# A graph network kernel on one core: transfers of 125 and 127 partitions issued as 112 rows and the rest, and loads between stages issued beside other work

## The chip, the cores and the metric

The kernel runs on one core of a Trainium2 chip. The metric is the device time of one launch in microseconds (us), the median of several executions. A profiled execution gives a trace: for each engine what it did, how long, and what ended the idle time before it. The engines are TensorE (PE, with its weight loads as PEld), VectorE (DVE), ScalarE (ACT), GpSimd (POOL) and SyncE (SP). SP computes nothing: it issues transfers (DMA) to a queue, and 16 DMA engines carry them out. "SPq" and "PEq" in a row are the sequencers of those engines.

## The reference

The network has four layers over 3125 nodes of 256 features, in float32. Each layer has a graph part, a mixing part and an expert part. Cut to the chain of parts:

```python
x = x + _L0_gnn_ref(...)  + _L0_mix_ref(...)     # attention over edges; attention over all nodes, linear form
x = x + _L0_ffn_ref(...)                          # graph attention gives scores; top 2 of 4 experts
x = _L1_gnn_ref(x, edge_index, W, b); x = x + _L1_mix_ref(...); x = x + _L1_ffn_ref(...)
x = _L2_gnn_ref(...); ... _L2_ffn_ref(...)        # 8 experts, each node is routed to its experts' rows
x = _L3_gnn_ref(...); ... _L3_ffn_ref(...)
# a graph part, the kind that recurs:
score = (Q[dst] * K[src]).sum(-1) / sqrt(D)       # one score per edge and head
out = segment_sum(exp(score - max) * V[src], dst) / segment_sum(exp(score - max), dst)
```

The residual terms and activations differ by layer and are shortened here. There are two lists of edges: 100,000 edges (`main`) for the graph parts and 65,536 (`gat`) for the first expert part.

## The kernel before

**Layout.** The nodes lie in SBUF as T = 25 tiles of NP = 125 partitions, 256 features each, so a whole array is `X[0:NP, :, :]`: 125 partitions x 25 pieces of 1 KB, 3.2 MB (3125 KB). `table_rows(t)` views a DRAM table of 3125 rows in the same shape. Edges are read as 127 rows of 784 (`full` = 127, and a last row of 432), two numbers and two attributes each.

**Stages.** The program is a row of blocks (`nc.Block()`). In a block each engine has its own list of instructions; the engines meet at the end of each block, so a block lasts as long as its slowest engine, SP's issuing included. Helpers make one block each: `on_vector(name, steps, loads, stores)` (SP issues the loads, DVE waits for them and runs `steps`, SP issues the stores and waits for them), `project` (matrix products), `turn_rows` (transposes X into XT on PE), `tile_norm` (layer norm, on DVE), `fill` (memsets).

**Order.** The names of the tiles tell the stage:
- `x_in` loads X. `sort_edges` "em" loads the edge list, pads the slot table `main_slots` in DRAM and sorts the edges into slots with 784 scattering transfers of POOL; `DenseStart` (projections that need X) runs beside it on the other engines, in `vector(i)`, `sync(i)` for each step i. `sort_edges` "eg" does the same for the `gat` list, with `DenseMix` beside it, which at its end stores X to DRAM (`a_parked`).
- `load_queries` issues the load of `a_Q`; `edge_rows` "mr" reads the sorted slots (`net_mr_data`, pieces of 128 bytes), and derives the node of each slot (`mr_node`). `edge_pass` "ae" then gathers rows per edge with POOL and sums them on PE and DVE. It uses X's space as scratch, so X is loaded back in `a_fin`.
- `layer0_experts` (b): `inner.load` issues 16 loads of weights (4 MB) in a block of its own; `b_norm`, `b_turn`, `edge_rows` "br", `b_att` (stores `b_table`), `edge_pass` "be" with the experts' products beside it; then a block loads four parts of 3.2 MB (`b_Y`), and `b_join`, `b_fin`, `b_bias`, `b_n`, `b_up` follow on DVE.
- `layer1_graph` (c) stores `c_table` beside a sum on DVE, then gathers. `layer2_graph` (e) stores `e_table`. `layer2_experts` (f) loads the second weights `w2` (8 MB), `b1`, `ln` in a block, norms (`f_norm2`), scatters rows with 50 POOL transfers (`routed_rows`), then computes. `layer3_graph` (g) stores `g_table` (`g_st`), gathers in "ge", loads a part of the table back (`g_own`), joins (`g_join`). `layer3_tokens` (h) stores gates (`h_st`), and `x_out` stores the result.

**What sets the order.** SP is the only queue for these transfers, and its instructions run in the order written. Waits are on semaphores: each transfer adds 16 when it is done, and the waiting instruction names the sum, for example `dve.wait_ge(back, 16)` in `edge_rows`.

Of the kernel before, what the change touches and what calls it, by code (L numbers as in the profile page):

```python
# [106 lines left out]
def sort_edges(nc, edge, src, dst, attr, E, const, name, beside, inv_deg=None, clear=None):  # L107
# [11 lines left out]
    with Scope(nc, name) as k:  # L119
# [12 lines left out]
        with Scope(nc, name + "1") as j:  # L132
# [10 lines left out]
            with nc.Block() as block:  # L143
                @block.sync
                def _(sp):
                    sp.wait_ge(cleared, 2)
                    for to, of in ((dst_i, dst), (src_i, src)):
                        sp.dma_start(to[0:full, :], of[0:full * J].rearrange("(p j) -> p j", j=J)).then_inc(loaded, 16)
                        if rest:
                            sp.dma_start(to[full:full + 1, 0:rest], of[full * J:E].rearrange("(p j) -> p j", p=1)).then_inc(loaded, 16)  # L150
                    if at is not None:
                        sp.dma_start(at[0:full, :, :], attr[0:full * J, :].rearrange("(p j) c -> p j c", j=J)).then_inc(loaded, 16)
# [3 lines left out]
                    sp.dma_start(edge["slots"][0:room, :].rearrange("(p c) f -> p c f", p=NP), pad[0:NP, :, :]).then_inc(filled, 16)  # L156
# [257 lines left out]
def edge_rows(nc, edge, const, name):  # L414
# [7 lines left out]
    with Scope(nc, name) as j:  # L422
# [9 lines left out]
        with nc.Block() as block:  # L432
            @block.sync
            def _(sp):
                sp.wait_ge(padded, 1)
                sp.dma_start(data[0:NP, :, :, :].rearrange("p g s f -> p g (s f)"), edge["slots"][0:edge["room"], :].rearrange("(g p s) f -> p g (s f)", p=NP, s=SLOTS)).then_inc(back, 16)
# [28 lines left out]
            def _(dve):  # L465
# [14 lines left out]
                dve.wait_ge(back, 16)  # L480
# [21 lines left out]
def edge_pass(nc, edge, table, kind, H, dv, row_width, per_target, scores, acc, const, name, ring, more=(), lent=None, lent_whole=None, lent_top=None, tops=False, beside=None, inner=None):  # L502
# [17 lines left out]
    with Scope(nc, name) as k:  # L520
# [49 lines left out]
        with nc.Block() as block:  # L570
# [770 lines left out]
def turn_rows(nc, rows, turned, const, name, halves=2):  # L1341


    with Scope(nc, name) as k:
# [3 lines left out]
        with nc.Block() as block:  # L1348
            @block.tensor
# [382 lines left out]
def finish_heads(nc, acc, H, dv, out, name, eps=0.0, eps_rows=None, loads=()):  # L1732

    with Scope(nc, name) as k:
# [14 lines left out]
        on_vector(nc, name, steps, loads)  # L1749


def join_self(nc, acc, values, own, H, dv, slope, name):

    W = H * (dv + 1)
    with Scope(nc, name) as k:
# [21 lines left out]
        def join(dve):  # L1777
            for t in range(T):
# [143 lines left out]
class DenseStart:  # L1922
# [6 lines left out]
    def __init__(self, nc, k, I, X, const):  # L1929
# [1434 lines left out]
```

## Time and profile before

| what | value |
|---|---|
| time, median of 3 runs | 11683.26 us (11679.92 to 11689.5) |
| the profiled execution | 11694.54 us, its span 11692.8 us |
| busy: PE / DVE / POOL / ACT | 7449.8 / 6037.7 / 6028.0 / 2346.4 us |
| mean granted TensorE clock | 0.754 of full |
| moved by DMA | 903.72 MB, mean 77 GB/s |
| hardware queue (SP's) | 200,106 packets, 274.86 MB |

The span runs from the first to the last instruction. No engine is busy for more than 64% of it: the program is a chain of stages with different limits, so that what counts for a change is, stage by stage, which wait ends last there. The `[... <-...]` at the end of a row of the timeline is the idle time of that engine just ahead of it, and what ended it.

### The profile page before, as it was taken

The page shows a single profiled execution, that of the slowest core. Times are in us where ns is not written, and L with a number is a line of the kernel's source. Part 1 is how long each engine was busy: PE and PEld are TensorE (multiplying, and loading weights), DVE is VectorE, ACT ScalarE, POOL GpSimd, SP SyncE. Part 2 cuts the span into 40 slices and gives each one's busy share as a digit, 9 for nine tenths or more (in the row PEclk, how much of TensorE's full clock was granted, in tenths as well). Part 3 has the DMA queues.
Part 4 walks back from the last instruction along what each step waited for, and adds up shares of the span by engine and source line. Part 5 has one row for each costly group of instructions (what it writes and reads, how often), then busy time and mean ns, then how long its engine had stood idle before and what let it go on. Part 6 is the DMA issues. An engine that isn't in the chain of part 4 may idle for free. (4 is left out here: it accounts for less than half of the span.)

```text
span 11692.8 us, 114013 instructions
## 1 busy us (share of the span) xinstructions
PE 7449.8 (64%) x32472; PEld 5910.8 (51%) x32472; DVE 6037.7 (52%) x17050; ACT 2346.4 (20%) x5596; POOL 6028.0 (52%) x6164
## 2 busy tenths in 40 slices
PE   3784185077775488836788476788629657776536
PEld 2553164055554378834666334566528545554424
DVE  6995287088986423232122235777631245554465
ACT  0331011011110155411122011144312111111001
POOL 0777557577773077715777405777510147775000
PEclk9765555578877677767889787888759878777767
DMA  1331032166666111733333602222723224447000
GB/s 39 97 94 53 10 104 79 40 200 198 197 195 107 29 22 22 20 54 93 106 105 105 65 8 53 54 54 54 42 67 112 84 75 109 109 108 82 18 4 24
DMA packets 478286, 903.72 MB, mean 77 GB/s; under 512 B 173139, under 2 KB 290029, under 8 KB 476915
## 3 DMA queue, kind: packets, MB, share of 16 engines
q0 software_dynamic: 277568, 621.62, 26.8%
q1 hardware_dynamic: 200106, 274.86, 7.4%
q8 instruction: 271, 4.44, 0.2%
q14 instruction: 341, 2.79, 0.1%
HBM read 827.17 MB, written 68.88 MB: 77 GB/s over the span
## 5 line engine op out<-in xcount | busy, mean ns | idle before, releaser
L581 POOL DMA_INDIRECT ee_rows<-e_table,net_mr_data x1000 | 1005.4, 1005 | 793.0 <-POOLq L1725 478.3
L581 POOL DMA_INDIRECT ge_rows<-g_table,net_mr_data x1000 | 958.4, 958 | 505.4 <-issue 302.6
L913 POOL DMA_INDIRECT ce_rows<-c_table,net_mr_data x1000 | 947.2, 947 | 337.4 <-issue 211.7
L402 POOL DMA_INDIRECT main_slots<-em_load,em_where x784 | 815.0, 1040 | 510.5 <-issue 260.0
L581 POOL DMA_INDIRECT ae_rows<-a_table,net_mr_data x752 | 721.3, 959 | 327.3 <-issue 227.0
L581 POOL DMA_INDIRECT be_rows<-b_table,bx_br_data x728 | 690.4, 948 | 296.2 <-issue 220.7
L936 PE MATMUL ce_part_ps<-ce_rows,net_eye 125*125 125x256 f32 x2000 | 583.4, 456 | 380.1 <-DMA ce_rows<-c_table,net_mr_data 379.9
L936 PEld LDWEIGHTS ce_part_ps<-ce_rows,net_eye 125*125 125x125 f32 x2000 | 450.6, 231 | 511.0 <-DMA ce_rows<-c_table,net_mr_data 426.0
L402 POOL DMA_INDIRECT gat_slots<-eg_load,eg_where x512 | 521.2, 1018 | 308.6 <-issue 168.7
L627 PE MATMUL ee_to_act<-ee_message,net_eye 125*125 125x256 f32 x2000 | 569.2, 448 | 60.4 <-DVE ee_part L784 58.8
L627 PE MATMUL ge_to_act<-ge_rows,net_eye 125*125 125x256 f32 x2000 | 586.1, 458 | 14.0 <-ACT ge_part L703 7.3
L1101 DVE TENSOR_TENSOR c_acc<-c_acc,ce_total_ps 125x512 f32 x125 | 85.9, 687 | 909.6 <-PE ce_total_ps L944 909.6
L627 PEld LDWEIGHTS ee_to_act<-ee_message,net_eye 125*125 125x125 f32 x2000 | 452.9, 230 | 155.1 <-DVE ee_part L784 61.7
L627 PEld LDWEIGHTS ge_to_act<-ge_rows,net_eye 125*125 125x125 f32 x2000 | 466.9, 237 | 114.6 <-DVE ge_part L784 14.1
L652 PE MATMUL ge_total_ps<-ge_part,ge_hot 125*125 125x272 f32 x500 | 207.6, 554 | 328.4 <-DVE g_acc L830 325.7
L652 PE MATMUL ae_total_ps<-ae_part,ae_hot 125*125 125x264 f32 x500 | 204.0, 547 | 333.4 <-DVE a_acc L830 329.4
L627 PE MATMUL ae_to_act<-ae_rows,net_eye 125*125 125x256 f32 x1504 | 405.9, 431 | 16.2 <-ACT ae_part L703 8.4
L359 PE MATMUL em_look_ps<-em_table,em_hot_tT 25*128 25x125 f32 x1568 | 308.5, 370 | 161.5 <-DVE em_hot_tT L385 160.4
L359 PEld LDWEIGHTS em_look_ps<-em_table,em_hot_tT 25*128 25x128 f32 x1568 | 283.0, 275 | 235.0 <-DVE em_hot_tT L385 206.7
L627 PEld LDWEIGHTS ae_to_act<-ae_rows,net_eye 125*125 125x125 f32 x1504 | 332.3, 224 | 85.4 <-DVE ae_part L784 18.3
L652 PE MATMUL ee_total_ps<-ee_part,ee_hot 125*125 125x264 f32 x500 | 178.6, 490 | 242.2 <-DVE e_acc L830 239.8
L749 DVE TENSOR_TENSOR ge_term<-ge_rows,ge_own_ps 125x64 f32<-125x64 f32 x125 | 27.6, 221 | 574.9 <-DMA ge_rows<-g_table,net_mr_data 574.9
(1006 smaller groups left out, 18238.0 us busy)
## 6 DMA issues: line engine op xcount, KB each, us to landing
em_key_row<-main_keys SPq DMA_DIRECT2D x98, 512.0 KB
f_w<-in_L_ffn_W_dram SPq DMA_DIRECT2D x40, 1024.0 KB, 11.8
eg_key_row<-gat_keys SPq DMA_DIRECT2D x64, 512.0 KB
ce_rows<-c_table,net_mr_data POOLq DMA_INDIRECT x1000, 2.8
ee_rows<-e_table,net_mr_data POOLq DMA_INDIRECT x1000, 2.6
ge_rows<-g_table,net_mr_data POOLq DMA_INDIRECT x1000, 2.8
main_slots<-em_load,em_where POOLq DMA_INDIRECT x784
b_own_rows<-bx_kept SPq DMA_DIRECT2D x100, 125.0 KB
```

The lines of the kernel that those rows point to most:

```text
L359: ins = pe.matmul(look_ps[i % 2][:, u, 0:NP], hot_tT[:, i % 2, u * 128:(u + 1) * 128], table[:, i % 2, u, 0:NP], start=True, stop=True)
L402: pool.indirect_dma_start(edge["slots"], bass.IndirectOffsetOnAxis(ap=where[:, c:c + 1], axis=0), load[:, c, :], None).then_inc(scattered, 16)
L581: pool.indirect_dma_start(rows[n][:, s, :], None, table, bass.IndirectOffsetOnAxis(ap=data[:, g, s, 0:1].bitcast(I32), axis=0)).then_inc(g ...
L627: ins = pe.matmul(part_ps(g), const["eye"][0:NP, 0:NP], values(g)[:, s, :], start=(s == 0), stop=(s == SLOTS - 1))
L652: ins = pe.matmul(total_ps[0:NP, q, 0:WA], hot[0:NP, g % HOTS, q * NP:(q + 1) * NP], part[0:NP, g % PARTS, :], start=True, stop=True)
L749: dve.tensor_tensor(term[0:NP, :, :], r[0:NP, :, VW:VW + H], own_ps[g % 2][0:NP, 0:H].unsqueeze(1).to_broadcast([NP, SLOTS, H]), ALU.add). ...
L913: pool.indirect_dma_start(rows[:, g % RING, s, :], None, table, bass.IndirectOffsetOnAxis(ap=data[:, g, s, 0:1].bitcast(I32), axis=0)).the ...
L936: pe.matmul(part_ps[g % 2][0:NP, 0:D], const["eye"][0:NP, 0:NP], rows[0:NP, g % RING, s, :], start=(s == 0), stop=(s == SLOTS - 1)).then_i ...
L1101: dve.tensor_tensor(at, at, total_ps[g % 2][0:NP, :, :], ALU.add).then_inc(added, 1)
```

## The change

A function `shares` cuts a transfer of more than 112 and fewer than 128 partitions into two, rows 0 to 111 and the rest (13 of 125, 15 of 127). It is applied to the loads of the edge list, the pad of the slots, every load and store of `on_vector`, the slot rows in `edge_rows`, X, `a_Q`, `a_parked` both ways, `b_Y`, `c_table` and `g_B`. Waits are raised by 16 for each transfer more. Loads move: X into the em block, behind the pad; `a_Q` behind the slot rows; X back beside the work of `a_fin`, awaited by SP in the block of `a_o`; `inner.load` into `b_turn`; `b_Y` into `b_join` and `b_fin`, awaited in `b_up`; the second weights of f into `routed_rows`; `g_B` into the ge pass, awaited in `g_join`.

```diff
+WIDE = 112
+def shares(to, of):
+    parts = to.shape[0]
+    if parts <= WIDE or parts == 128:
+        return [(to, of)]
+    return [(to[0:WIDE], of[0:WIDE]), (to[WIDE:parts], of[WIDE:parts])]
...
@@ sort_edges
-                        sp.dma_start(to[0:full, :], of[0:full * J].rearrange("(p j) -> p j", j=J)).then_inc(loaded, 16)
+                        for piece, piece_of in shares(to[0:full, :], of[0:full * J].rearrange("(p j) -> p j", j=J)):
+                            sp.dma_start(piece, piece_of).then_inc(loaded, 16)
...
+                    if send is not None:
+                        send(sp)
                     for n, to in enumerate(("keys", "tiles")):
...
@@ edge_rows
-                sp.dma_start(data[0:NP, :, :, :]...).then_inc(back, 16)
+                for piece, piece_of in shares(data[0:NP, :, :, :]...):
+                    sp.dma_start(piece, piece_of).then_inc(back, 16)
+                if send is not None:
+                    send(sp)
...
-                dve.wait_ge(back, 16)
+                dve.wait_ge(back, 32)
@@ edge_pass
+                    if send is not None and b == 1:
+                        send(sp)
@@ on_vector
+        loads, stores = ([piece for pair in pairs for piece in shares(*pair)] for pairs in (loads, stores))
...
+                if send is not None:
+                    send(sp)
@@ join_self
+            if come is not None:
+                dve.wait_ge(come, 32)
@@ DenseStart
+    def take_back(self, sp):
+        for to, of in shares(self.X[0:NP, :, :], table_rows(self.parked)):
+            sp.dma_start(to, of).then_inc(self.x_back, 16)
+
+    def wait_back(self, sp):
+        sp.wait_ge(self.x_back, 32)
@@ DenseStart.vector
         if i == 0:
             dve.memset(self.VK[:, :, :], 0.0)
+            dve.wait_ge(self.x_loaded, 32)
@@ layer0_graph
-            finish_heads(nc, acc, 8, 32, Q, "a_fin", eps=1e-8, loads=[(X[0:NP, :, :], table_rows(parked))])
+            finish_heads(nc, acc, 8, 32, Q, "a_fin", eps=1e-8, send=start.take_back)
...
-            project(..., "a_o", bias=I["L0_gnn_Wo_b"])
+            project(..., "a_o", bias=I["L0_gnn_Wo_b"], send=start.wait_back)
@@ layer0_experts
-            inner.load()
...
-                turn_rows(nc, A, XT, const, "b_turn")
+                turn_rows(nc, A, XT, const, "b_turn", send=inner.load)
...
-        with nc.Block() as block:
-            @block.sync
-            def _(sp):
-                for e in range(4):
-                    sp.dma_start(Y[0:NP, e * T:(e + 1) * T, :], inner.rows[...]).then_inc(rows_in[e], 16)
-        join_self(nc, acc, h, own[0:NP, :, :], 4, 4, 0.2, "b_join")
-        finish_heads(nc, acc, 4, 4, agg, "b_fin", eps=1e-16)
+        join_self(nc, acc, h, own[0:NP, :, :], 4, 4, 0.2, "b_join", send=take_first)   # take(sp, 0), take(sp, 1)
+        finish_heads(nc, acc, 4, 4, agg, "b_fin", eps=1e-16, send=take_last)           # take(sp, 2), take(sp, 3)
...
-                dve.wait_ge(rows_in[e], 16)
+                dve.wait_ge(rows_in[e], 32)
@@ layer2_experts
-                    for e in range(8):
-                        sp.dma_start(w2[:, e, :, :], ...).then_inc(loaded2, 16)
...
-            routed_rows(..., w1, I["L2_ffn_W1"], loaded1)
+            routed_rows(..., w1, I["L2_ffn_W1"], loaded1, load_second)
@@ layer3_graph
-            edge_pass(..., "ge", ring=5, tops=True)
-            on_vector(nc, "g_own", lambda dve: None, loads=[(B[0:NP, :, :], table_rows(table[0:N, :])[:, :, 0:D])])
-            join_self(nc, acc, B, own[0:NP, :, :], 8, 32, 0.2, "g_join")
+            edge_pass(..., "ge", ring=5, tops=True, send=load_own)
+            join_self(nc, acc, B, own[0:NP, :, :], 8, 32, 0.2, "g_join", come=own_loaded)
@@ program
-        on_vector(nc, "x_in", lambda dve: None, loads=[(X[0:NP, :, :], table_rows(I["x"]))])
```

At the start of the program SP had this order: X in a block of its own, then the edge list (destinations, sources, attributes), then the pad of the slots.

```order
L1209 UNCONDITIONAL_BRANCH
L1212 DMA net_X<-in_x_dram 125x25x256
L1208 UNCONDITIONAL_BRANCH
L144 UNCONDITIONAL_BRANCH
L148 DMA em_dst_i<-in_dst_dram 127x784
L150 DMA em_dst_i<-in_dst_dram 1x432
L148 DMA em_src_i<-in_src_dram 127x784
L150 DMA em_src_i<-in_src_dram 1x432
L152 DMA em_at<-in_edge_attr_dram 127x1568
L154 DMA em_at<-in_edge_attr_dram 1x864
L156 DMA main_slots<-em_pad 125x4000
L161 DMA main_keys<-em_turned 128x128 x6
```

It now begins with the edge list. From the sources on:

```order
L161 DMA em_src_i<-in_src_dram 112x784
L161 DMA em_src_i<-in_src_dram 15x784
L163 DMA em_src_i<-in_src_dram 1x432
L166 DMA em_at<-in_edge_attr_dram 112x1568
L166 DMA em_at<-in_edge_attr_dram 15x1568
L168 DMA em_at<-in_edge_attr_dram 1x864
L171 DMA main_slots<-em_pad 112x4000
L171 DMA main_slots<-em_pad 13x4000
L1973 DMA net_X<-in_x_dram 112x25x256
L1973 DMA net_X<-in_x_dram 13x25x256
L178 DMA main_keys<-em_turned 128x128 x6
```

The block of x_in and its branches are gone, and X's two transfers follow behind the pad's, ahead of `main_keys`. In `edge_rows` "mr" SP had, from the load of `a_Q` in a block of its own to the stores of the nodes:

```order
L1942 DMA a_Q<-a_queries 125x25x256
L1939 UNCONDITIONAL_BRANCH
L433 UNCONDITIONAL_BRANCH
L436 DMA net_mr_data<-main_slots 125x125x32
L438 DMA main_nodes<-mr_edges 1x1
L439 DMA main_nodes<-mr_edges 1x1
L440 DMA main_nodes<-mr_nodeT 125x125
```

It now has, in one block:

```order
L454 DMA net_mr_data<-main_slots 112x125x32
L454 DMA net_mr_data<-main_slots 13x125x32
L1980 DMA a_Q<-a_queries 112x25x256
L1980 DMA a_Q<-a_queries 13x25x256
L458 DMA main_nodes<-mr_edges 1x1
L459 DMA main_nodes<-mr_edges 1x1
L460 DMA main_nodes<-mr_nodeT 125x125
```

The slot rows went ahead of `a_Q`, and `a_Q` stands ahead of the node stores (`main_nodes`) in the same block. After the be pass SP had the four parts of `b_Y` in one block, then five blocks with nothing for it, then the gain and shift of `b_n`:

```order
L2348 UNCONDITIONAL_BRANCH
L2351 DMA b_Y<-b_own_rows 125x25x256 x4
L2347 UNCONDITIONAL_BRANCH
L1209 UNCONDITIONAL_BRANCH x5
L1212 DMA b_n_gain<-in_L_ffn_ln_gamma_dram 125x16
L1212 DMA b_n_shift<-in_L_ffn_ln_beta_dram 125x16
```

It now has:

```order
L1232 UNCONDITIONAL_BRANCH x2
L2393 DMA b_Y<-b_own_rows 112x25x256
L2393 DMA b_Y<-b_own_rows 13x25x256
L2393 DMA b_Y<-b_own_rows 112x25x256
L2393 DMA b_Y<-b_own_rows 13x25x256
L1231 UNCONDITIONAL_BRANCH
L1232 UNCONDITIONAL_BRANCH
L2393 DMA b_Y<-b_own_rows 112x25x256
L2393 DMA b_Y<-b_own_rows 13x25x256
L2393 DMA b_Y<-b_own_rows 112x25x256
L2393 DMA b_Y<-b_own_rows 13x25x256
L1231 UNCONDITIONAL_BRANCH
```

The block of its own is gone; two parts stand in the block of `b_join_j` and two in that of `b_fin`, and the gain and shift of `b_n` follow them on the queue. The instructions of PE, DVE, ACT and POOL and their order are as before, but for the branches of the blocks that went.

## Rows read from the trace of the kernel before

**Rows 1.** Windows: us, each engine's busy time, PEclk, DMA share, GB/s.

```profile
64.00:80.00 16.00, 0.00 (x0) 0.00 (x0) 0.00 (x0) 0.00 (x0) 0.00 (x0) 1.00 0.06 26
6.00:33.00 27.00, 0.00 (x0) 0.00 (x0) 0.00 (x0) 0.00 (x0) 0.00 (x0) 1.00 0.33 110
2256.00:2285.00 29.00, 0.00 (x0) 0.00 (x0) 0.00 (x0) 0.00 (x0) 0.00 (x0) 0.50 0.43 70
3986.00:3996.00 10.00, 0.00 (x0) 0.00 (x0) 0.00 (x0) 0.00 (x0) 0.00 (x0) 0.50 0.94 297
8620.00:8636.00 16.00, 0.00 (x0) 0.00 (x0) 0.00 (x0) 0.00 (x0) 0.00 (x0) 0.50 1.08 347
8664.00:8728.00 64.00, 0.00 (x0) 0.00 (x0) 0.00 (x0) 0.00 (x0) 47.97 (x50) 0.50 0.38 135
```

**Rows 2.** Timeline of the start: start us, us, engine line op; idle before.

```profile
36.32 0.71 DVE L201 MEMSET em_dst_i<- 128x784 int32 x1 [32.93 <-PEq L1208]
39.56 0.25 SPq L148 DMA_DIRECT2D em_dst_i<-in_dst_dram  x1
103.64 0.57 DVE L210 CAST em_key<-em_dst_i 128x784 f32<-128x784 int32 x1 [59.56 <-DMA em_at<-in_edge_attr_dram]
```

**Rows 3.** Timeline of edge_rows "mr".

```profile
2229.68 22.68 SPq L436 DMA_DIRECT2D net_mr_data<-main_slots  x1
2287.69 0.28 DVE L481 COPY mr_node<-net_mr_data 125x125 f32<-125x125 f32 x1 [50.07 <-DMA net_mr_data<-main_slots]
```

**Rows 4.** Timeline of a_fin, VectorE.

```profile
3760.30 0.35 DVE L1740 TENSOR_SCALAR a_fin_inverse<-a_acc 125x200 f32<-125x200 f32 x1 [31.27 <-DMA net_X<-a_parked]
3762.20 8.47 DVE L1747 TENSOR_TENSOR a_Q<-a_acc,a_fin_inverse 125x256 f32<-125x256 f32 x25
```

**Rows 5.** Timeline of the start of b, VectorE and TensorE.

```profile
3998.54 8.26 DVE L1316 BATCH_NORM_STATS2 b_norm_stats<-net_X 125x6 f32<-125x256 f32 x25 [14.75 <-PEq L2246]
4016.35 7.84 PE L1356 MATMUL b_turn_bank<-net_eye,b_A 125*128 125x125 f32 x50 [73.11 <-PEq L1298]
4049.40 0.23 DVE L481 COPY br_node<-bx_br_data 125x91 f32<-125x91 f32 x1 [16.88 <-DMA bx_br_data<-gat_slots]
4099.15 0.06 DVE L832 MEMSET be_low<- 8x1 f32 x1 [10.66 <-PEq L1208]
```

**Rows 6.** Timeline from the be pass to b_n.

```profile
5096.10 80.62 SPq L2351 DMA_DIRECT2D b_Y<-b_own_rows  x4
5177.26 0.26 DVE L1761 SCALAR_TENSOR_TENSOR b_join_own_w<-b_own 125x100 f32<-125x100 f32 x1 [84.40 <-PEq L2347]
5182.38 0.18 DVE L1780 TENSOR_TENSOR b_acc<-b_acc,b_join_gone 125x20 f32<-125x20 f32 x1 [3.42 <-PEq L1717]
5211.32 0.57 DVE L1255 TENSOR_REDUCE b_n_mean<-b_agg 125x25 f32<-125x400 f32 x1 [16.95 <-DMA b_n_shift<-in_L_ffn_ln_beta_dram]
```

**Rows 7.** Timeline: first work behind the stores of three tables.

```profile
5355.92 0.06 DVE L1169 MEMSET ce_v_t<- 128x2 f32 x1 [16.57 <-PEq L2394]
7095.79 5.78 DVE L1729 MEMSET e_acc<- 128x6864 f32 x1 [22.80 <-issue]
9481.27 0.06 DVE L832 MEMSET ge_low<- 8x1 f32 x1 [33.10 <-PEq L1208]
```

**Rows 8.** Timeline behind the second weights of f.

```profile
8645.25 8.26 DVE L1316 BATCH_NORM_STATS2 f_norm_stats<-f_A 125x6 f32<-125x256 f32 x25 [27.21 <-PEq L3079]
```

**Rows 9.** Timeline behind g_own.

```profile
10864.42 0.37 DVE L1761 SCALAR_TENSOR_TENSOR g_join_own_w<-g_own 125x200 f32<-125x200 f32 x1 [31.30 <-PEq L1208]
```

**Rows 10.** Waits of SP's queue: us in total, times, longest us.

```profile
SPq L1208 <- DMA out_dram<-net_X: 27.7, 1, 27.7
SPq L1208 <- DMA h_w<-h_gates: 8.4, 1, 8.4
```

**Rows 11.** The DMA issues: count, KB each, us from issue to landing.

```profile
main_keys<-em_turned SPq DMA_DIRECT2D x6, 64.0 KB, 1.7
f_ln<-in_L_ffn_ln_b_dram SPq DMA_DIRECT2D x1, 8.0 KB, 4.5
```

More of the change, by code:

```diff
@@ L151, in _ @@
                     if at is not None:
-                        sp.dma_start(at[0:full, :, :], attr[0:full * J, :].rearrange("(p j) c -> p j c", j=J)).then_inc(loaded, 16)
+                        for piece, piece_of in shares(at[0:full, :, :], attr[0:full * J, :].rearrange("(p j) c -> p j c", j=J)):
+                            sp.dma_start(piece, piece_of).then_inc(loaded, 16)
                         if rest:
@@ L155, in _ @@
                     sp.wait_ge(padded, 1)
-                    sp.dma_start(edge["slots"][0:room, :].rearrange("(p c) f -> p c f", p=NP), pad[0:NP, :, :]).then_inc(filled, 16)
+                    for piece, piece_of in shares(edge["slots"][0:room, :].rearrange("(p c) f -> p c f", p=NP), pad[0:NP, :, :]):
+                        sp.dma_start(piece, piece_of).then_inc(filled, 16)
+                    if send is not None:
+                        send(sp)
                     for n, to in enumerate(("keys", "tiles")):
@@ L435, in _ @@
                 sp.wait_ge(padded, 1)
-                sp.dma_start(data[0:NP, :, :, :].rearrange("p g s f -> p g (s f)"), edge["slots"][0:edge["room"], :].rearrange("(g p s) f -> p g (s f)", p=NP, s=SLOTS)).then_inc(back, 16)
+                for piece, piece_of in shares(data[0:NP, :, :, :].rearrange("p g s f -> p g (s f)"), edge["slots"][0:edge["room"], :].rearrange("(g p s) f -> p g (s f)", p=NP, s=SLOTS)):
+                    sp.dma_start(piece, piece_of).then_inc(back, 16)
+                if send is not None:
+                    send(sp)
                 sp.wait_ge(flat_ready, 1)
@@ L499, with edge_pass @@
 BLOCK = 4
-def edge_pass(nc, edge, table, kind, H, dv, row_width, per_target, scores, acc, const, name, ring, more=(), lent=None, lent_whole=None, lent_top=None, tops=False, beside=None, inner=None):
+def edge_pass(nc, edge, table, kind, H, dv, row_width, per_target, scores, acc, const, name, ring, more=(), lent=None, lent_whole=None, lent_top=None, tops=False, beside=None, inner=None, send=None):
     G, data, ids = edge["G"], edge["data"], edge["tile_of"]
@@ L1192, in along, with on_vector @@
     return row.unsqueeze(0).to_broadcast([parts] + list(row.shape))
-def on_vector(nc, name, steps, loads=(), stores=(), roots=()):
+def on_vector(nc, name, steps, loads=(), stores=(), roots=(), send=None):
     with Scope(nc, name) as k:
@@ L1348, in turn_rows, with _ @@
         with nc.Block() as block:
+            @block.sync
+            def _(sp):
+                if send is not None:
+                    send(sp)
             @block.tensor
@@ L1373, in _, with project @@
                 copies(dve, 1, dve.tensor_copy)
-def project(nc, parts, weights, cols, put, name, bias=None, loads=(), last=None, weights_sb=None, bias_sb=None):
+def project(nc, parts, weights, cols, put, name, bias=None, loads=(), last=None, weights_sb=None, bias_sb=None, send=None):
     with Scope(nc, name) as k:
@@ L1747, in steps, with join_self @@
                 dve.tensor_tensor(out[0:NP, t, 0:H * dv].rearrange("p (h v) -> p h v", h=H), heads[:, t, :, 0:dv], inverse[0:NP, t, :].unsqueeze(2).to_broadcast([NP, H, dv]), ALU.mult)
-        on_vector(nc, name, steps, loads)
-def join_self(nc, acc, values, own, H, dv, slope, name):
+        on_vector(nc, name, steps, send=send)
+def join_self(nc, acc, values, own, H, dv, slope, name, come=None, send=None):
     W = H * (dv + 1)
@@ L2159, in sync @@
             sp.wait_ge(self.added, T)
-            sp.dma_start(table_rows(self.start.parked), self.X[0:NP, :, :]).then_inc(self.start.x_parked, 16)
+            for to, of in shares(table_rows(self.start.parked), self.X[0:NP, :, :]):
+                sp.dma_start(to, of).then_inc(self.start.x_parked, 16)
     def sync_end(self, sp):
@@ L2219, in layer0_graph @@
             turn_rows(nc, B, XT, const, "a_turn2")
-            project(nc, halves(XT), I["L0_gnn_Wo_w"], D, put_rows(B, add=A), "a_o", bias=I["L0_gnn_Wo_b"])
+            project(nc, halves(XT), I["L0_gnn_Wo_w"], D, put_rows(B, add=A), "a_o", bias=I["L0_gnn_Wo_b"], send=start.wait_back)
             tile_norm(nc, B, B, "a_n1", gain=I["L0_gnn_ln1_g"], shift=I["L0_gnn_ln1_b"])
```

94 lines of the change are left out of this document (54 added, 40 removed).

## The prediction, made before the run

> **What bounds the kernel now.** I first read the busy shares (no engine above 64%), then the timeline at every boundary between stages, then the waits of SP's queue, and last the windows with their DMA share. Between stages all the engines stand still while one transfer runs: 32.93 us ahead of the first work of the em block and 59.56 us behind the loads of the edge list [rows 2], 50.07 us for the slot rows [rows 3], 31.27 us for X [rows 4], 14.75, 16.88 and 10.66 us in b [rows 5], 84.40 us for b_Y [rows 6], 16.57, 22.80 and 33.10 us behind the tables [rows 7], 27.21 us for the second weights [rows 8], 31.30 us for g_B [rows 9], 27.7 and 8.4 us at the end of out and h [rows 10]. The windows show what limits them. With 125 partitions X comes at 110 GB/s with a DMA share of 0.33, a third of 16 engines; the edge list, 127 partitions, at 26 GB/s with a share of 0.06, one engine of 16; weights of 128 partitions at 297 and 347 GB/s with 0.94 and 1.08 [rows 1]. So these waits end late because a transfer of 125 rows has 5 engines (25 rows each) and one of 127 rows has one. The long stages between them (sorts and gathers, bound by POOL, PE and DVE) are untouched, so the gain can only come out of these waits, some 480 us in all.
>
> **The price of a split transfer.** No row of before shows 112 rows. The nearest from above is 128 partitions: 16 engines. The nearest from below is 125: 5 engines. 128 is a multiple of 16, 125 of 5 and 127 of no number up to 16 but 1; 112 is 7 times 16, so I take 16 engines, and for 13 rows 13. The busiest engine then carries 7 + 1 = 8 rows in place of 25. With 1.7 us fixed from issue to landing [rows 11], a transfer of T us on 5 engines becomes 1.7 + 0.32 (T - 1.7). For 3.2 MB, T = 31 us, that is 11.1 us. By 347 GB/s it is 9.2 + 1.7, by 297 GB/s 10.8 + 1.7 [rows 1]. The Trainium skill has a rule on this (DMA: Bandwidth & Descriptors, "How many engines (k)"): the most engines, up to 16, that divide the outer size of both sides. It would give 112 rows 16 engines, and leaves the sum as it is; the shares of 0.33 and 0.06 agree.
>
> **Part by part**, gains in us against the profiled execution's 11694.54 (span 11692.8, 1.7 around it), which stands 11.3 above the median of the runs:
> - x_in, the block goes: 32.93 less 1.6 of block entry, 31.3. X now lands behind the pad in em, where the sort of 784 scatters hides it; if that cover were gone, 11.
> - Edge list: issued from 39.56 on, awaited until 103.64 [rows 2]. On 16 engines its 1.6 MB need 4.6 us at 347 GB/s, 1.7, and about 1 of issues, so they land at about 46.8, behind VectorE's memsets (which end at 103.64 - 59.56 = 44.1): 57.
> - mr: the slot rows, 2.0 MB at 70 GB/s [rows 1], were issued at 2229.68 behind a_Q and lasted until 2287.69. 29.2 us become 11, landing at about 2240.7, 3 us behind VectorE's own work, which ends at 2287.69 - 50.07 = 2237.6: 47. Behind them stand now the two transfers of a_Q, and behind these on SP the stores of the nodes; SP's next issue is held until a large transfer is nearly through (22.68 us at the slot rows behind a_Q [rows 3]). That gives back 5: 42.
> - a_fin: the wait of 31.27 goes; X lands in about 11 us beside 10.5 us of VectorE [rows 4] and the 8 of a_turn2 (b_turn, the same work, takes 7.84 [rows 5]), ahead of SP's wait in a_o. 31.
> - inner.load: 14.75 goes [rows 5], but its 16 issues take some 14 us and now stand in b_turn, whose PE work is 7.84 in a block of 10. The block grows by 5.4: 9.3.
> - br: 1.46 MB at the slot rows' 70 GB/s and 1.7 are 22.5, and become 8.4; less 2.1 for the tail of inner.load ahead of it: 12. b_table: of 10.66 about 9 are the store, which becomes 4: 5.
> - b_Y: from the last issue of the be pass (5096.1) to b_n at 5211.32 are 115.2 us [rows 6]. Loads of 12.8 MB need 36.9 us at 347 GB/s, and 1.7; they start behind b_join's first part, which takes 5.1 (5177.26 to 5182.38) and would begin at 5177.26 - 84.40 + 1.7 of entry = 5094.6, so 3.6 us behind 5096.1; the loads of gain and shift queue behind them and add 3.8. 46 in place of 115.2: 69. The work of b_join_j and b_fin is inside. VectorE of b_up finds b_Y there.
> - c_table [rows 7]: a store of 31 us, so VectorE's sum beside it ends 31 - 16.57 = 14 us after the issue, and a store of 11 is hidden: 16.57 less 1.4 of entry, 15.2. e_table: 22.80 less 2 of entry, 20.8, becomes 7.8: 13. g_table: 33.10 less 1.6, 31.5, becomes 11.2: 20.3.
> - Second weights of f: 27.21 [rows 8]; the 8 MB (24 us at 347 GB/s) run beside 64 us of 50 scatters (8664 to 8728 [rows 1]). 26.9. If the scatters are slowed, some of it comes back (below).
> - g_B: 31.30 [rows 9], loaded beside the gathers of block 1 and needed only behind the pass; less 0.5 of issues: 30.8.
> - h_st: 8.4 become 3.8, less 0.3 for an issue: 4.3; out: 27.7 become 10 and an issue more, 16.5 [rows 10]. Small ones (gains, biases): 1.
>
> Sum 31.3 + 57 + 42 + 31 + 9.3 + 12 + 5 + 69 + 15.2 + 13 + 20.3 + 26.9 + 30.8 + 4.3 + 16.5 + 1 = 384.6, say 385. The profiled execution would be 11,310, the median 11683.3 - 385 = **11,298**. The added waits (SP in a_o, come in g_join, x_loaded in DenseStart) have nothing left to wait for. The some 36 more issues cost about 0.3 us each on SP, mostly in waits of its own.
>
> **Bounds.** Small pieces (128 bytes in mr and br, 80 in b_table): below, nothing from more engines (rival 1, 41 less); above, as costed. The f_ln load of 1024 pieces of 8 bytes landed 4.5 us behind its issue [rows 11]; 1.7 of that is fixed, so pieces can come at one in 2.7 ns or faster. The slot rows need 16,000 pieces in 29 us, 1.8 ns each. These two lie close, so the row does not exclude a limit of the queue. I take full scaling, as the slot rows' share of 0.43 shows 5 engines more than busy [rows 1]. Rate 297 for 347 GB/s: the 1 KB transfers left on the path (some 26 MB) cost 13 more. inner.load costs up to 14.75 (nothing hidden), 9 more. The moved loads beside POOL's transfers (f, g): up to 15 for f, if half of its 24 us delays the scatters, and a few for g. Upwards: mr gives back nothing (+5), X's issue and b_n nothing (+5), a faster rate (+5). Together about 11,275 to 11,335 for the forecast case.
>
> **Rivals.**
> 1. Small pieces don't get faster: something ahead of the engines sets 1.8 ns a piece. Mr: data land at 2229.7 + 31 = 2260.7, gain 27 less 5, so 20 lost; br loses 12, b_table 5, h_st 4.3: 11,298 + 41 = 11,339. For it: the closeness above; against it: engines seen busy. Chance 0.12.
> 2. The split does nothing, as both shares queue for the same few engines, and only the moves count: x_in 31.3, a_fin 19 (X takes 31 us against 19 of cover), f 26.9, g_B 30.8, inner.load 9.3, b_Y 4 (its 111 us of transfer stay), mr 3: 124, so 11,559. Against it: 347 GB/s on 128 partitions [rows 1]. Chance 0.06. The Trainium skill says of two transfers to disjoint partition halves not to bother, since they serialize and one of 128 partitions should be used (DMA: Bandwidth & Descriptors, "Rules for kernel authors"). Followed to the letter it is this rival; its case starts from halves that already have 16 engines.
> 3. Slower: a share of 112 rows gets fewer engines than 5. The 5-engine transfers that the path keeps (b_Y 111, slot rows and table g 30 each, c, out and a_Q 28 each, br 21, e 19) are about 290 us; on k engines they cost 290 (5/k - 1) more, against 124 of the moves and 61 (1 - 1/k) at the edge list. The point is k = 3.2; at one engine, as 127 rows have it, 1160 - 124 = 1036 slower: about 12,720. For it: 127 rows do worse than 125. Against it: 128 have 16. Chance 0.02.
> 4. The moves hurt: SP held in mr, b_turn and the ge pass, gathers of POOL starved by g_B, scatters by 8 MB of weights, X and a_Q loads beside the sort's first steps. Each is 5 to 25 us; together 30 to 80, so 11,330 to 11,380. Chance 0.10.
>
> **How the numbers follow.** The forecast case has 0.70, and 11,298 is its time. Of the rest, rival 1 and half of rival 4 lie below 11,360. The range is 11,265 to 11,360. This measurement can tell about 0.2% (23 us) from no change: all but rival 3 are faster by more; a mix that ends within 23 us would need nearly all of 385 lost, 0.01. Faster 0.97, same 0.01, slower 0.02.
>
> **What the profile after would show.** Right: the windows of the edge list, b_Y, c_table and out with a DMA share near 1 and 300 GB/s or more; em_key at about 15 to 16 us; mr_node within 5 us of VectorE's own work; no idle over 5 us on VectorE ahead of a_fin_inverse, f_norm_stats and g_join_own_w; 45 to 50 us from the be pass to b_n_mean. Wrong, and which step: a share of 0.33 on the 112 rows (rival 2); 0.4 and 70 GB/s on the slot rows alone (rival 1); f's 50 scatters in clearly more than 64 us or the ge pass longer than before (rival 4).

## The result, and the profile after

| | median | lowest to highest | runs |
|---|---|---|---|
| before | 11690.95 us | 11679.92 to 11698.43 | 8 |
| changed | 11360.93 us | 11354.15 to 11377.27 | 8 |

The ratio is 0.972, with a 95% interval of 0.9709 to 0.973: 330 us faster. The forecast of 385 us of gain was 55 too large. The forecast time was 11,298, at most 11,360: the measured one lies 63 us above the first and 1 us above the second. Of the 63, 8 are not the change's, as the median of the kernel before is 11690.95 over these 8 runs and was 11683.26 over the 3 from which the forecast starts. The profiled execution took 11359.9 us (span 11358.2) against 11694.54, a gain of 334.6. On another chip of the experiments the changed kernel gained 332 (11,659.7 to 11,327.9).

The same windows as in [rows 1], where the changed kernel now has the like (us, each engine's busy time, clock, DMA share, GB/s): the edge list, the slot rows, b_Y, f's second weights, and the store of the result, its main part and its end.

```profile
9.00:16.00 7.00, 0.00 (x0) 0.00 (x0) 3.66 (x3) 0.00 (x0) 3.66 (x2) 1.00 0.91 253
2145.00:2152.00 7.00, 0.00 (x0) 0.00 (x0) 3.83 (x3) 0.00 (x0) 0.00 (x0) 0.50 1.62 145
4928.00:4948.00 20.00, 0.00 (x0) 0.00 (x0) 5.93 (x66) 0.00 (x0) 0.00 (x0) 0.50 1.09 207
8388.00:8412.00 24.00, 0.00 (x0) 0.00 (x0) 0.00 (x0) 0.00 (x0) 18.21 (x20) 0.50 1.01 330
11344.00:11354.00 10.00, 0.00 (x0) 0.00 (x0) 0.00 (x0) 0.00 (x0) 0.00 (x0) 0.50 0.96 292
11354.00:11357.50 3.50, 0.00 (x0) 0.00 (x0) 0.00 (x0) 0.00 (x0) 0.00 (x0) 0.50 0.48 81
```

But for the end of the store the shares are near 1 or above it, so all 16 engines are at work. The rates differ all the same. Weights and the store's main part reach 330 and 292 GB/s, the edge list 253, b_Y stays at 207, the slot rows at 145 with a share of 1.62, and the store of the result ends in 3.5 us at 81 GB/s with a share of 0.48. A share of 1 with a low rate says that the engines are busy and each piece takes longer.

The start of the sort, and edge_rows "mr" ([rows 2, 3] are those of before):

```profile
17.19 0.57 DVE L227 CAST em_key<-em_dst_i 128x784 f32<-128x784 int32 x1 [4.38 <-DMA em_at<-in_edge_attr_dram]
...
2140.77 12.58 SPq L454 DMA_DIRECT2D net_mr_data<-main_slots  x2
2160.11 0.29 DVE L501 COPY mr_node<-net_mr_data 125x125 f32<-125x125 f32 x1 [11.12 <-DMA net_mr_data<-main_slots]
2163.97 0.85 SPq L460 DMA_DIRECT2D main_nodes<-mr_nodeT  x1
2175.49 0.25 SPq L462 DMA_DIRECT2D mr_prev<-main_nodes  x1
2178.50 0.29 DVE L508 TENSOR_TENSOR mr_fresh<-mr_nodeT,mr_prev 125x125 f32<-125x125 f32 x1 [16.55 <-DMA mr_nxt<-main_nodes]
```

VectorE gets the edge list at 17.19 in place of 103.64 (86.45 earlier: x_in 31.3, the list 55.2). The slot rows land 19.3 us behind their issue, and the pair behind them shows the second miss: the node store issued at 2163.97 is followed by a load issued 11.5 us later, when the store has landed; before, it was 2.2 us (2290.10 to 2292.27).

The first work behind each other boundary, in the order of [rows 4, 5, 7]:

```profile
3610.60 0.35 DVE L1772 TENSOR_SCALAR a_fin_inverse<-a_acc 125x200 f32<-125x200 f32 x1 [0.32 <-PEq L590]
3883.96 0.23 DVE L501 COPY br_node<-bx_br_data 125x91 f32<-125x91 f32 x1 [10.39 <-DMA bx_br_data<-gat_slots]
3930.08 0.06 DVE L854 MEMSET be_low<- 8x1 f32 x1 [7.18 <-PEq L1231]
5122.04 0.06 DVE L1191 MEMSET ce_v_t<- 128x2 f32 x1 [1.15 <-PEq L2444]
6844.91 5.78 DVE L1761 MEMSET e_acc<- 128x6864 f32 x1 [10.85 <-issue]
9187.47 0.06 DVE L854 MEMSET ge_low<- 8x1 f32 x1 [15.12 <-PEq L1231]
```

The idle times of 31.27 and 16.57 us are gone but for 0.32 and 1.15, and so are the 14.75, 27.21 and 31.30 of [rows 5, 8, 9] (0.30, 0.37 and 0.32 now); those of br (16.88, now 10.39), b_table (10.66, now 7.18), e_table (22.80, now 10.85) and g_table (33.10, now 15.12) are shorter. The stretch of b_Y against [rows 6]:

```profile
4926.97 55.10 SPq L2393 DMA_DIRECT2D b_Y<-b_own_rows  x8
4950.17 0.33 DVE L1772 TENSOR_SCALAR b_fin_inverse<-b_acc 125x100 f32<-125x100 f32 x1 [16.16 <-PEq L1231]
4982.64 0.58 DVE L2404 TENSOR_TENSOR b_agg<-b_agg,b_att 125x400 f32<-125x400 f32 x1 [28.98 <-PEq L1231]
4993.37 0.57 DVE L1280 TENSOR_REDUCE b_n_mean<-b_agg 125x25 f32<-125x400 f32 x1 [10.15 <-DMA b_n_shift<-in_L_ffn_ln_beta_dram]
```

SP issues the eight shares from 4926.97 on, is held by its queue in the blocks of b_join_j (until 4949.6) and b_fin (until 4982.1), and VectorE, with 7 and 3.5 us of work in them, waits 16.16 and 28.98 us at their ends. SP's waits at the two stores of [rows 10]:

```profile
SPq L1231 <- DMA h_w<-h_gates: 9.3, 1, 9.3
SPq L1231 <- DMA out_dram<-net_X: 8.5, 1, 8.5
```

The result's 8.5 stands behind 5.61 us in which SP was held at the second share, so its store lasts 14.1 from issue to end (28.0 before). The store of h's gates lasted longer than before.

Gains by boundary, from the starts of the same instructions in the two traces, against the forecast:

| part | forecast | measured |
|---|---|---|
| x_in; edge list | 31.3; 57 | 31.3; 55.2 |
| mr with a_Q | 42 | 28 |
| a_fin | 31 | 31 |
| inner.load; br; b_table | 9.3; 12; 5 | 9.6; 6.2; 3.6 |
| b_Y | 69 | 44 |
| c_table; e_table; g_table | 15.2; 13; 20.3 | 15.7; 12; 18 |
| f; g_B | 26.9; 30.8 | 26.4; 30.7 |
| h_st; out | 4.3; 16.5 | -2.5; 13.8 |

These sum to 323. The rest of the 334.6 lies in the long passes, which the change leaves alone and which vary by some us from one trace to the next. The misses add up to about 60.

### The profile page after: what moved, and what is told of

Read it like the earlier page. It is cut to its first block and busy times, and to the rows that moved or that the text cites. A ratio compares the mean times of both kernels' runs of the same rounds, so it can differ in the third digit from the quotient of the medians.

```text
span 11358.2 us, 113972 instructions
## 1 busy us (share of the span) xinstructions
PE 7419.4 (65%) x32472; PEld 5884.5 (52%) x32472; DVE 6038.4 (53%) x17050; ACT 2347.9 (21%) x5596; POOL 6032.6 (53%) x6164
## 5 line engine op out<-in xcount | busy, mean ns | idle before, releaser
L649 PE MATMUL ae_to_act<-ae_rows,net_eye 125*125 125x256 f32 x1504 | 410.1, 434 | 15.7 <-ACT ae_part L725 8.2
```

What stands on the lines that cost most here:

```text
L649: ins = pe.matmul(part_ps(g), const["eye"][0:NP, 0:NP], values(g)[:, s, :], start=(s == 0), stop=(s == SLOTS - 1))
```

## Experiments

The kernels ran in three groups, each on a chip of its own. The kernel before took 11643.5, 11659.7 and 11644.6 us there, so a kernel is compared by its ratio to the kernel before on its own chip.

**How much is the cut, and how much the moves?** The first kernel lets `shares` return the whole transfer and lowers the waits to match; the second applies `shares` to the kernel before.

```diff
@@ moves_only: shares
-    return [(to[0:WIDE], of[0:WIDE]), (to[WIDE:parts], of[WIDE:parts])]
+    return [(to, of)]
```

> The changed kernel with no transfer cut in two (every wait lowered to match); only the moves stay. By the forecast's sum the moves are worth 124 us, so about 11,560 to 11,567. If the cut is worth nothing, it is as fast as the changed kernel (11,361). If the moves need the cut to be hidden, it is above 11,600.

> The kernel before with the transfers cut into 112 rows and the rest, and nothing moved. My reading of the two traces: edge list 55, x_in and X back 16 to 19 each, slot rows a_Q first 25 to 30, b_Y 50, g_B 17, tables and out 65: 240 to 260 us faster than before, about 11,440. If the moves carry most of the gain it is above 11,560; if they carry none, 11,361.

Moves only: 11552.7 us, ratio 0.9924 (0.9907 to 0.994), 91 us faster than before. Cut only: 11408.6, ratio 0.9797 (0.978 to 0.9813), 235 faster, a little less than the 240 to 260 expected. The two add up to 326, about the changed kernel's gain. So the cut is worth more than twice the moves, and rival 2 falls. The moves alone gave 33 less than the 124 of my sum. Most of that is lost at the start:

```profile
89.61 23.19 SPq L176 DMA_DIRECT2D main_keys<-em_turned  x7
283.94 1.46 POOL L417 DMA_INDIRECT main_slots<-em_load,em_where  x1 [271.17 <-DVE em_where L391]
```

VectorE has the edge list at 72.25, but the stores of the keys are held on SP behind the uncut pad and the uncut X, and POOL's first scatter comes 211.7 us behind VectorE's start. It was 190.9 in the kernel before (103.64 to 294.52) and is 190.9 again in the changed kernel. So 21 of the 31 us of x_in are lost again where X is not cut: the move hides X only together with the cut. Two smaller losses are at br, whose slot rows take 27.0 us instead of 23.0 behind the tail of inner.load, and at b_Y, 5 us slower than before where the sum had 4 of gain.

**What does a transfer cost by itself?**

> This kernel computes nothing of the network: it fills arrays with ones and moves them, one case behind the other, each awaited before the next is issued, so that a transfer's time stands alone. Cases: 25 pieces of 1 KB a partition for 125, 128, 112, 96, 64 and 13 partitions (13 at the top and at the bottom of the array), 112 + 13 and 80 + 45 together, four of them in a row, slot rows of 125 pieces of 128 bytes, and stores. Theory A, that the second share is what is dear (13 rows side by side, with 25 pieces each, do not run at 13 engines' rate): 112 rows alone take 2.87 MB / 347 GB/s + 1.7 = 10 us, 13 rows alone 4 us or more, the two together 14. Theory B, that 112 rows themselves run slower than 128 (240 instead of 347 GB/s): 112 alone 13.6 us, 13 alone 2.5, 80 + 45 no better. Theory C, that four transfers in a row slow each other: each alone 11 us, four in a row 60. Small pieces: by my forecast 112 + 13 slot rows take 11 us; if something ahead of the engines limits them, 16 to 19 us, and 128 rows take as long as 112 + 13.

VectorE's idle time ahead of each mark is the time of the case. In order, loads of 25 pieces of 1 KB a partition: 125 partitions, 128, 112, 13, 112 + 13; then four in a row of 112 + 13, of 125 and of 128; then slot rows (pieces of 128 bytes) of 125 and of 112 + 13; last a store of 112 + 13.

```profile
176.16 0.06 DVE L82 MEMSET after_ld_end<- 1x1 f32 x1 [28.95 <-DMA X<-wide]
187.99 0.06 DVE L82 MEMSET after_ld_end<- 1x1 f32 x1 [11.77 <-DMA X<-wide]
202.02 0.06 DVE L82 MEMSET after_ld_end<- 1x1 f32 x1 [13.97 <-DMA X<-wide]
207.75 0.06 DVE L82 MEMSET after_ld13hi_end<- 1x1 f32 x1 [5.68 <-DMA X<-wide]
230.77 0.06 DVE L82 MEMSET after_ld_end<- 1x1 f32 x1 [17.39 <-DMA X<-wide]
...
376.09 0.06 DVE L82 MEMSET after_four_end<- 1x1 f32 x1 [64.41 <-DMA Y<-parts]
534.23 0.06 DVE L82 MEMSET after_four_end<- 1x1 f32 x1 [108.19 <-DMA Y<-parts]
574.33 0.06 DVE L82 MEMSET after_four_end<- 1x1 f32 x1 [40.04 <-DMA Y<-wide]
...
680.36 0.06 DVE L82 MEMSET after_sl_end<- 1x1 f32 x1 [30.84 <-DMA S<-slots]
...
722.36 0.06 DVE L82 MEMSET after_sl_end<- 1x1 f32 x1 [13.83 <-DMA S<-slots]
736.27 0.06 DVE L82 MEMSET after_st_end<- 1x1 f32 x1 [13.86 <-DMA wide<-X]
```

My price of 11.1 us for 112 + 13 is wrong: it is 17.4, and 16.1 in a row of four (64.41 / 4). Theories A and B are both right in part. 112 rows take 13.97, longer than 128 rows with 11.77, though they are an eighth less (four in a row: 49.82 against 40.04); 80 + 45 take 21.17; and 13 rows cost 5.7 alone, 5.5 at the bottom, and 3.4 when they stand behind the 112. Theory C falls: four in a row cost less each. Small pieces do gain from 16 engines (30.84 to 13.83), so rival 1 falls as a limit ahead of the engines. Stores of 112 + 13 (13.86) are dearer than 11.1 too.

**Where the rows lie.**

> Computes nothing of the network, as the first kernel of transfers: each case alone. The first one gave 5.7 us for 13 rows, 14.0 for 112 rows, 17.4 for both, 11.8 for 128. Theory P, that the rows of one stretch of partitions share a limit near 85 GB/s whatever engines carry them: 32 rows side by side (0.82 MB) take 10 us, 32 rows four apart 4 to 5; 16 side by side 6.5, eight apart 3; 13 rows nine apart 3 instead of 5.7. Theory L, that few pieces an engine are slow by themselves: spacing changes nothing. If 112 rows are slow because 7 rows an engine do not fall on the chip's own grouping of 8, a load of 128 rows that reads three rows too many from a longer table takes 12 instead of 17.4, and four of them 42 instead of 64. Slot rows with the network's own stride of 16,000 bytes: 19 us if the stride is what made them slower in the network (19.3) than in the first kernel (13.8); 13.8 if it is something else of the network; with VectorE at work beside it, no change.

In order: 32 rows side by side, 32 four apart, 16 side by side, 16 eight apart, 13 nine apart; then 112 + 13, one load of 128 partitions that reads three rows too many, and four of those in a row.

```profile
296.47 0.06 DVE L83 MEMSET after_ld32top_end<- 1x1 f32 x1 [6.12 <-DMA X<-flat]
301.54 0.06 DVE L83 MEMSET after_ld32every_end<- 1x1 f32 x1 [5.01 <-DMA X<-flat]
307.06 0.06 DVE L83 MEMSET after_ld16top_end<- 1x1 f32 x1 [5.46 <-DMA X<-flat]
311.42 0.06 DVE L83 MEMSET after_ld16every_end<- 1x1 f32 x1 [4.30 <-DMA X<-flat]
315.39 0.06 DVE L83 MEMSET after_ld13every_end<- 1x1 f32 x1 [3.92 <-DMA X<-flat]
...
359.25 0.06 DVE L83 MEMSET after_ld_end<- 1x1 f32 x1 [16.57 <-DMA X<-flat]
...
433.55 0.06 DVE L83 MEMSET after_over_end<- 1x1 f32 x1 [10.88 <-DMA X<-flat]
469.92 0.06 DVE L83 MEMSET after_four_over_end<- 1x1 f32 x1 [36.31 <-DMA Y<-flat]
```

Spacing the same rows apart saves 1.1 to 1.8 us (6.12 to 5.01, 5.46 to 4.30, 5.68 to 3.92; in the cases set apart the rows read from DRAM lie apart too, so the runs do not tell the two sides from each other), but 32 rows side by side take 6.12 and not 10: theory P is right in direction, its limit of 85 GB/s is not. 112 + 13 (16.57) is the best of the cuts: 120 + 5 take 21.27, 100 + 25 take 25.20, and 13 ahead of 112 is the same (16.73). 128 partitions with rows of 125 read over their end take 10.88, and four 36.31 in place of 64.41. The network's stride leaves the slot rows at 13.56, and VectorE at work beside them at 13.8, so neither explains their 19.3 in the network. A small part of it shows in two kernels further down: where a_Q is issued only when the slot rows have landed, they take 17.9 us (q_on_act) and 17.5 (nodes_first), so 1.4 to 1.9 of the 19.3 are a_Q's, which was issued 12.9 us behind them.

**The offset of the slot rows.**

> Computes nothing of the network. The slot rows took 19.3 us in the network and 13.6 to 13.8 alone; neither stride nor VectorE's work made the difference. Left over: the array that takes them lies 32 bytes off a multiple of 64 in the network (byte 47456 of a partition) and on one in the kernels of transfers. Theory: a piece of 128 bytes that lands 32 bytes off a line of 64 costs more, so 112 + 13 shares take 19 us at offsets of 32, 16, 96 and 4 bytes, and 13.6 at 0 and 64; whole, on 5 engines, little changes (30.9); pieces of 1 KB change by less than 1 us. Rival, that it is something of the network's state: 13.6 at every offset. If the offset in DRAM matters, the from_ cases show it.

In order, 112 + 13 slot rows into an array 0, 32 and 64 bytes off a multiple of 128 bytes in the partition, then the whole transfer of 125 at 32.

```profile
133.40 0.06 DVE L72 MEMSET after_slots_by_bytes_end<- 1x1 f32 x1 [13.69 <-DMA S<-rows]
151.75 0.06 DVE L72 MEMSET after_slots_by_bytes_end<- 1x1 f32 x1 [18.29 <-DMA S<-rows]
169.30 0.06 DVE L72 MEMSET after_slots_by_bytes_end<- 1x1 f32 x1 [17.50 <-DMA S<-rows]
...
289.64 0.06 DVE L72 MEMSET after_whole_by_bytes_end<- 1x1 f32 x1 [30.93 <-DMA S<-rows]
```

The offset is most of it, with one correction: 64 bytes off is slow too (17.50), so only the multiple of 128 is fast (13.69; 16, 96 and 4 bytes off took 20.10, 18.32 and 19.75). Byte 47456, where the array of mr begins, is 96 off. On 5 engines nothing shows (30.95 at 0, 30.93 at 32), which is why the trace of before could not tell. Offsets in DRAM (13.05, 13.66) and pieces of 1 KB (17.49, 17.18, 17.29 at 0, 32 and 64) do not care. The same in the network:

```diff
@@ aligned: row_tiles
+    k.sb(name + "_gap", [128, 8])
     edge["data"] = k.sb(name + "_data", [128, G, SLOTS, 4])
```

> The changed kernel with 32 bytes of SBUF left free ahead of each of the two arrays of slot rows. That of mr moves onto a multiple of 64 bytes, that of br stays 32 bytes off one (the two gaps add up), so one kernel holds both cases. Theory of the offset: mr's slot rows land 13.7 us behind their issue instead of 19.3 (and what stands behind them moves up by 5), br's still 16 to 17; total 4 to 6 us faster than the changed kernel. Rival: both as before, no change in time.

The array of mr begins at byte 47488, a multiple of 128, that of br 32 bytes off:

```profile
2139.82 9.50 SPq L455 DMA_DIRECT2D net_mr_data<-main_slots  x2
2154.32 0.29 DVE L502 COPY mr_node<-net_mr_data 125x125 f32<-125x125 f32 x1 [6.29 <-DMA net_mr_data<-main_slots]
...
3856.08 12.66 SPq L455 DMA_DIRECT2D bx_br_data<-gat_slots  x2
3872.81 0.23 DVE L502 COPY br_node<-bx_br_data 125x91 f32<-125x91 f32 x1 [10.32 <-DMA bx_br_data<-gat_slots]
```

14.5 us in mr in place of 19.3, and br unchanged at 16.7. The time was 11310.1, ratio 0.9715 (0.9701 to 0.9728): within the interval of the changed kernel's, so the 5 us are shown by the trace alone.

**What stands behind a_Q.** One kernel issues it from ScalarE's queue once the slot rows have landed, the other as SP's last of the block.

```diff
@@ q_on_act: edge_rows
+            @block.scalar
+            def _(act):
+                if send is not None:
+                    act.wait_ge(back, 32)
+                    send(act)
```

> The changed kernel with a_Q's two transfers issued by ScalarE's queue behind the slot rows, instead of by SP's ahead of the node stores. Theory, that the node stores land 11 us late because they stand behind 3.2 MB in SP's rings: they land about 2 us behind their issue, a_Q still lands beside the rest of edge_rows, and the pass starts 9 to 11 us earlier. Rival, that the 16 engines serve both queues in turn and a small store still waits for a_Q: 0 to 4 us.

> The changed kernel with a_Q issued by SP as the last of edge_rows, behind the node stores and loads, and awaited ahead of the pass as before. Theory: the stores and loads of nodes take 2 us each instead of 9 to 12, the block ends 11 to 12 us earlier, and a_Q's 15 us lie beside 7 us of fill, so 4 to 6 us faster in all. Rival, that the wait for a_Q ahead of the pass takes all of it: no change.

On ScalarE's queue it is 11332.6 against 11327.9 for the changed kernel on the same chip: no gain, the rival was right.

```profile
2163.43 0.25 SPq L458 DMA_DIRECT2D main_nodes<-mr_nodeT  x1
2172.19 0.25 SPq L460 DMA_DIRECT2D mr_prev<-main_nodes  x1
2180.26 0.29 DVE L512 TENSOR_TENSOR mr_fresh<-mr_nodeT,mr_prev 125x125 f32<-125x125 f32 x1 [17.43 <-DMA mr_nxt<-main_nodes]
```

The node store issued at 2163.43 still holds the next for 8.8 us, and the loads behind it take 8.1: the delay is not one of the order on SP's queue. What the two queues share are the 16 engines, so I read it as the small transfers waiting there for a_Q. (The Trainium skill says the same of transfers from different engines: DMA: Bandwidth & Descriptors, "Issuing engines are not separate DMA queues"; the trace agrees.) With a_Q last, stores and loads take 2.1 and 3.0 us again, VectorE waits 4.83 us for a_Q ahead of the pass, and from the slot rows' issue to the pass it is 47.7 us in place of 51.6. The time (11316.0, ratio 0.9718, 0.9704 to 0.9731) does not show 4 us.

> The changed kernel itself, so that the others of this call are compared with it on one chip: 0.972 of the kernel before, as measured.

11327.9, ratio 0.9718 (0.9705 to 0.9732).

**b_Y apart.**

```diff
@@ y_spread: layer0_experts
         def take_first(sp):
             take(sp, 0)
-            take(sp, 1)
...
-        finish_heads(nc, acc, 4, 4, agg, "b_fin", eps=1e-16, send=take_last)
+        finish_heads(nc, acc, 4, 4, agg, "b_fin", eps=1e-16)
...
+        tile_norm(nc, agg, agg, "b_n", ..., send=take_next)      # take(sp, 1)
...
+        on_vector(nc, "b_up", gather_up, send=take_last)
```

> The changed kernel with the four parts of b_Y issued later and apart: the first in b_join_j, the second in b_n behind its gain and shift, the third and fourth in b_up, whose loop awaits part by part. Theory 1, that the missing 20 us at b_Y is the time SP and the gain's load stand behind 12.8 MB that run at 207 GB/s: VectorE's chain from b_join to b_up no longer waits, b_up starts near 4966 instead of 5012 and waits a little for its last part, 40 to 46 us faster than the changed kernel, about 11,318. Rival, that the transfers as such bound this stretch wherever they stand (12.8 MB at 207 GB/s are 62 us): at most 15 us faster.

11282.0, ratio 0.9691 (0.9675 to 0.9707) against 0.972: about 34 us faster than the changed kernel, less than the 40 to 46 expected.

```profile
4920.61 47.38 SPq L2393 DMA_DIRECT2D b_Y<-b_own_rows  x6
4926.83 0.57 DVE L1280 TENSOR_REDUCE b_n_mean<-b_agg 125x25 f32<-125x400 f32 x1 [8.23 <-DMA b_n_shift<-in_L_ffn_ln_beta_dram]
4946.15 30.12 DVE L2421 SCALAR_TENSOR_TENSOR net_X<-b_Y,b_gates,net_X 125x256 f32<-125x256 f32 x75 [0.42 <-PEq L1231]
4979.34 9.99 DVE L2421 SCALAR_TENSOR_TENSOR net_X<-b_Y,b_gates,net_X 125x256 f32<-125x256 f32 x25 [3.07 <-DMA b_Y<-b_own_rows]
```

From b_join's first work (4901.59) to c_norm (4989.78) it is 88.2 us in place of 131.4. VectorE waits 8.23 us for gain and shift and 3.07 for the last part of b_Y: the transfers themselves did not bound this stretch, what was queued and blocked behind them did. Theory 1 holds, with 43 us in the trace and 34 in the time.

**Together.**

> The changed kernel with b_Y spread (31 to 43 us), a_Q on ScalarE's queue (10 us), and inner.load issued in b_norm instead of b_turn, beside 16 us of VectorE (5.6 us of the block, and 3 of the slot rows of br behind its tail): 50 to 60 us faster than the changed kernel, 0.967 of the kernel before. If the 4 MB of inner.load disturb the norm or the block waits for their issue, 45.

> b_Y spread, inner.load in b_norm, both arrays of slot rows on multiples of 64 bytes, a_Q last in edge_rows and loaded as 128 partitions from a table three rows longer (10.9 us instead of 16.6 in the kernel of transfers). Against the changed kernel: 43 + 8 + 5 + 3 + 10 = about 65 us faster, 0.966 of the kernel before. If the offset is no cause, 58.

best: 11280.9, ratio 0.9672 (0.9659 to 0.9686), 47 us faster than the changed kernel on its chip, where 50 to 60 were expected with 10 of them from ScalarE's queue, which brought nothing. best2: 11249.25, ratio 0.9657 (0.9644 to 0.967), 395 us faster than before: it beats both kernels. In its trace the stretch from the slot rows' issue to the pass is 37.2 us (51.6), from b_norm to br_node 38.4 (50.3), and from b_join to c_norm 88.0 (131.4).

## Why the prediction was wrong

- **The mechanism held.** The waits were transfers on 5 engines and on one, 112 rows get 16, and each moved load left its boundary. x_in, the edge list, a_fin, inner.load, c_table, f and g_B came within 2 us of their terms.
- **The step that failed is the price of a split transfer**, 11.1 us for 3.2 MB, by which the busiest engine's 8 rows run at the rate of 128 partitions. On 16 engines 112 + 13 rows take 16.1 to 17.4 us. I had said that no row of before shows 112 rows, and took for the range the two rates of 128 partitions, 297 and 347 GB/s; b_Y ran at 207. The bound should have gone down much further: it only asked how many engines, not whether a piece costs the same on each of 16. Two rows of 112 and of 13 alone, as measured above, would have given it.
- **b_Y**, the largest term, follows from that: 64.4 for the four parts in place of 36.9 + 1.7, which is the 25 us missing of 69. That they were on the path at all was a second thing that I let stand ("the loads of gain and shift queue behind them"): y_spread took 43 us out of it.
- **mr** missed 14: 8.3 in the slot rows (19.3 for 11), of which 4.8 are the offset (14.5 us in aligned) and the rest is the same price (13.7 alone) and a_Q beside them; and 5.9 behind a_Q: from mr_node to mr_fresh it is 18.4 us, before 7.5, so 10.9 went where I had given back 5. My 5 counted SP's being held, not that the store then waits in the engines.
- **br** missed 6: 16.8 us for the 8.4 and 2.1 of the forecast. With inner.load moved into b_norm it is 13.7 (best), and with the array on a multiple of 128 as well 10.5 (best2). So the tail of inner.load cost 3.1, the offset 3.2, and the 2.1 left over are the price.
- **Small stores:** b_table 3.6 of 5. h_st, 3125 pieces of 4 bytes, got 2.5 slower where 4.3 were forecast. Rival 1 had this direction for the smallest pieces; why they gain nothing is open, and was not tried.
- **out, g_table, e_table** lost 2.7, 2.3 and 1. The end of the store at 81 GB/s fits the 13 rows.
- **Rivals.** 1 fell as put (a limit ahead of the engines): slot rows do scale, by 2.2. 2 fell (the cut alone gave 235 us), and its sum of the moves, 124, was 33 too high, 21 of it at X, whose cover by the sort it took for granted; 3 fell. 4 came true in one place, mr's node stores; f's scatters took 62.9 us as before with 8 MB beside them.
- **Signs named ahead.** The idle times ahead of a_fin_inverse, f_norm_stats and g_join_own_w went. The 300 GB/s on the edge list and b_Y (253, 207), mr_node within 5 us of VectorE's own work (11.1) and the 45 to 50 us to b_n_mean (71, from the instant in which the kernel before began to load b_Y) did not come.

Why does the second share cost 3.4 to 3.7 us, when each of its 13 engines carries one row? 64 partitions took 10.20 us in the first kernel of transfers, hardly less than 128 with 11.77, so a transfer does not get cheaper with fewer rows an engine; and 16 rows set eight apart, or 32 set four apart, were faster than side by side. So the number of engines alone does not set the time; it seems to matter which partitions are written, though the rows read from DRAM were spaced with them. The Trainium skill has a map for this (SBUF — State Buffer, "Door 1: The DMA port swizzle"): 16 ports take the transfers, each serves four partitions in a row and the four that lie 32 further on, and a transfer's bandwidth goes with the ports that it reaches. By it 13 rows in a row reach 4 ports with up to 4 rows each, half of what a port gets in a whole transfer; 64 rows reach 8 ports with 8 rows each, as many as a port has of 128. The order of the times here agrees, for 64 rows, for 13 and 16 side by side (5.68, 5.46) and apart (3.92, 4.30). The prediction went by the number of engines and left this out.

Still open is why 112 rows take 2.2 us more than 128, when no port has more rows: that 7 rows an engine cross the groups of four, so that two engines meet at one port, is an argument that no run here tests. 112 rows at the other end of the array (13.67) and 96 (13.89) are slow alike.

## What to carry to other kernels

Count the engines of a transfer by its DMA share, and then price the new shape by running that shape alone: a kernel that issues each case and marks its end costs less than one wrong term. A large load ahead of small ones costs twice: SP is held while it drains, and the small ones wait whichever of the two queues they come from, so issue the small and awaited ones first and let the large one stand beside the next work. Where rows allow it, load 128 partitions and read over the end instead of cutting 125, and lay arrays that take 128-byte pieces on a multiple of 128 bytes.

## What the runs showed that I had not expected

- 112 partitions of 25 KB load in 13.97 us, 128 in 11.77, 96 in 13.89.
- 13 rows side by side cost 5.68 us, nine apart 3.92; 16 rows 5.46 and 4.30.
- Pieces of 128 bytes: 13.7 us at a multiple of 128 bytes of SBUF, 17.5 to 20.1 elsewhere on 16 engines, 30.9 at either on 5.
- A small store behind or beside 3.2 MB took 9 to 11.5 us instead of 2.2, from one queue or from two.
